# Routing stage of a fused transformer kernel: order of the staggered turns

### Which function is being tuned?

```python
x = x + _L0_attn_a_ref(_layernorm(x), ...)
x = x + _L0_ffn_ref(_layernorm(x), ...)
x = x + _L0_attn_b_ref(_layernorm(x), ...)
x = x + _L0_ffn_ref(_layernorm(x), ...)

def _L0_ffn_ref(x, Wr, Wg, Wu, Wd, Sg, Su, Sd):   # 8 experts, the best 2 of each token
    xt = x.reshape(T, H)
    scores = jax.nn.softmax(xt @ Wr, axis=-1)
    topk_w, topk_idx = jax.lax.top_k(scores, TOP_K)
    topk_w = topk_w / (topk_w.sum(axis=-1, keepdims=True) + EPS)
    g = jax.nn.silu(jnp.einsum('th,ehd->etd', xt, Wg))
    u = jnp.einsum('th,ehd->etd', xt, Wu)
    out_all = jnp.einsum('etd,edh->eth', g * u, Wd)
    gathered = out_all[topk_idx, tok, :]
    out = jnp.sum(gathered * topk_w[..., None], axis=1).reshape(B, S, H)
    shared = jax.nn.silu(x @ Sg) * (x @ Su) @ Sd
    return out + shared
```

### Which lines change?

The order of the calls in the routing stage is altered on every engine, and the waits with it. TensorE makes the logits one sequence ahead and the transposes two ahead; the prefix counts (`place_tensor`) stand before the way down of the sequence before. VectorE begins a turn with the logits of the turn before, makes the statistics three ahead, and does places ahead of gates, with the addition to x (`shared_add_vector`) behind both. ScalarE normalises two ahead, GpSimd makes the reciprocal deviations three ahead. The gate and the up products of the shared expert are functions of their own. Two pairs of small products on VectorE (128x32 each) become one instruction each with a broadcast operand. The last six turns are written out instead of two. The diff, cut to its core:

```diff
--- before.py
+++ after.py
@@ -716,16 +716,16 @@
             return x_sb[:, bass.ds(t, 1), :].rearrange("p o d -> p (o d)")
 
         def route_pairs(eng, batch):
-            batch(0, 0, 0, 0, 2)
-            batch(1, 1, 1, 0, 2)
-            with eng.Fori(0, (SEQS - 4) // PAY_RING) as i:
+            batch(0, 0, 0, 0, 3)
+            batch(1, 1, 1, 0, 3)
+            with eng.Fori(0, (SEQS - 4) // PAY_RING - 1) as i:
                 for k in range(2, 2 + PAY_RING):
-                    batch(PAY_RING * i + k, k % 2, k % PAY_RING, i + k // PAY_RING, 2)
-            batch(SEQS - 2, 0, PAY_RING - 2, PAY_USES - 1, 1)
-            batch(SEQS - 1, 1, PAY_RING - 1, PAY_USES - 1, 0)
-
-        def next_slot(slot, use):
-            return (slot + 1) % PAY_RING, use + (slot + 1) // PAY_RING
+                    batch(PAY_RING * i + k, k % 2, k % PAY_RING, i + k // PAY_RING, 3)
+            for b in range(SEQS - 6, SEQS):
+                batch(b, b % 2, b % PAY_RING, b // PAY_RING, min(SEQS - 1 - b, 3))
+
+        def slot_after(slot, use, n):
+            return (slot + n) % PAY_RING, use + (slot + n) // PAY_RING
 
         def route_stats_vector(dve, f, b, par):
             z = fs
@@ -742,6 +742,8 @@
 
         def route_rstd_gpsimd(pool, f, b, par):
             z = fs
+            if not (isinstance(b, int) and b < 2):
+                pool.wait_ge(z["f_xn"], f * SEQS + b - 1)
             pool.wait_ge(z["f_eps"], f * SEQS + b + 1)
             pool.tensor_tensor(rstd[par][:, :], var_eps[:, :], half_neg[:, :], ALU.pow).then_inc(z["f_rstd"], 1)
 
@@ -855,19 +857,18 @@
         def gates_vector(dve, f, b):
             z = fs
             n = (f * SEQS + b) * R_STEPS
-            dve.wait_ge(z["r_step"], n + 11)
-            for k in range(TOPK):
-                last = dve.tensor_tensor(picked[:, k, :, :], pick[:, k, :, :], score[:, :, :], ALU.mult)
-            last.then_inc(z["r_step"], 1)
-            dve.wait_ge(z["r_step"], n + 12)
+            dve.tensor_tensor(picked[:, :, :, :], pick[:, :, :, :],
+                              score[:, :, :].rearrange("p (o t) e -> p o t e", o=1).to_broadcast([P, TOPK, QT, E]),
+                              ALU.mult).then_inc(z["r_step"], 1)
+            dve.wait_ge(z["r_step"], n + 14)
             dve.tensor_reduce(gate2[:, :, :], picked[:, :, :, :], AX.X, ALU.add).then_inc(z["r_step"], 1)
-            dve.wait_ge(z["r_step"], n + 13)
+            dve.wait_ge(z["r_step"], n + 15)
             dve.tensor_tensor(r_sum[:, :], gate2[:, 0, :], gate2[:, 1, :], ALU.add).then_inc(z["r_step"], 1)
-            dve.wait_ge(z["r_step"], n + 14)
+            dve.wait_ge(z["r_step"], n + 16)
             dve.tensor_scalar(r_max[:, :], r_sum[:, :], ROUTE_EPS, None, ALU.add).then_inc(z["r_step"], 1)
-            dve.wait_ge(z["r_step"], n + 15)
+            dve.wait_ge(z["r_step"], n + 17)
             dve.reciprocal(r_one[:, :], r_max[:, :]).then_inc(z["r_step"], 1)
-            dve.wait_ge(z["r_step"], n + 16)
+            dve.wait_ge(z["r_step"], n + 18)
             dve.tensor_tensor(gates[:, bass.ds(b * QT, QT), :].rearrange("p t k -> p k t"), gate2[:, :, :],
                               r_one[:, :].rearrange("p (o t) -> p o t", o=1).to_broadcast([P, TOPK, QT]),
                               ALU.mult).then_inc(z["gated"], 1)
@@ -876,7 +877,7 @@
             z = fs
             pe.wait_ge(z["chosen"], f * SEQS + b + 1)
             if not (isinstance(b, int) and b == 0):
-                pe.wait_ge(z["r_step"], (f * SEQS + b) * R_STEPS)
+                pe.wait_ge(z["r_step"], (f * SEQS + b - 1) * R_STEPS + 13)
             flat = chosen[:, :, :].rearrange("p t e -> p (t e)")
             pe.matmul(bank[5][:, 0:QT * E], tri_bf[:, :], flat, start=True, stop=False, skip_group_check=True)
             for t in range(QT):
@@ -894,12 +895,11 @@
             dve.tensor_tensor(pos[:, :, :], bank[5][:, 0:QT * E].rearrange("p (t e) -> p t e", t=QT),
                               run[:, :].rearrange("p (o e) -> p o e", o=1).to_broadcast([P, QT, E]),
                               ALU.add).then_inc(z["r_step"], 1)
-            dve.wait_ge(z["r_step"], n + 17)
-            dve.wait_ge(z["gated"], f * SEQS + b + 1)
+            dve.wait_ge(z["r_step"], n + 12)
             dve.tensor_tensor(run[:, :], bank[5][:, QT * E:(QT + 1) * E], run[:, :], ALU.add).then_inc(z["r_step"], 1)
-            for k in range(TOPK):
-                last = dve.tensor_tensor(picked[:, k, :, :], pick[:, k, :, :], pos[:, :, :], ALU.mult)
-            last.then_inc(z["placed"], 1)
+            dve.tensor_tensor(picked[:, :, :, :], pick[:, :, :, :],
+                              pos[:, :, :].rearrange("p (o t) e -> p o t e", o=1).to_broadcast([P, TOPK, QT, E]),
+                              ALU.mult).then_inc(z["placed"], 1)
             dve.wait_ge(z["placed"], f * SEQS + b + 1)
             dve.tensor_reduce(pos_f[:, :, :], picked[:, :, :, :], AX.X, ALU.add).then_inc(z["pos_sum"], 1)
             dve.wait_ge(z["pos_sum"], f * SEQS + b + 1)
@@ -917,17 +917,20 @@
                         out_offset=bass.IndirectOffsetOnAxis(ap=pos_i[slot][:, k, t:t + 1], axis=0),
                         in_=pay[slot][:, t, k, :], in_offset=None).then_inc(z[f"pay_out{slot}"], 16)
 
-        def shared_tensor(pe, f, b, par, k):
+        def shared_gate_tensor(pe, f, b, par, k):
             z, m = fs, (f * SEQS + b) * FC + k
             c = slice(k * P, (k + 1) * P)
-            g, u = w_gu_h[:, 0, :], w_gu_l[:, 0, :]
+            pe.wait_ge(z["f_lo"], f * SEQS + b + 1)
             if not (isinstance(b, int) and b == 0):
                 pe.wait_ge(z["silu_done"], m - 1)
-            mm3(pe, bank[k][:, :], g[:, c], u[:, c], xh[par][:, :], xl[par][:, :]).then_inc(z["gate_mm"], 1)
+            mm3(pe, bank[k][:, :], w_gu_h[:, 0, c], w_gu_l[:, 0, c], xh[par][:, :], xl[par][:, :]).then_inc(z["gate_mm"], 1)
+
+        def shared_up_tensor(pe, f, b, par, k):
+            z, m = fs, (f * SEQS + b) * FC + k
+            c = slice(F + k * P, F + (k + 1) * P)
             if not (isinstance(b, int) and b == 0):
                 pe.wait_ge(z["hid_done"], m - 1)
-            c = slice(F + k * P, F + (k + 1) * P)
-            mm3(pe, bank[2 + k][:, :], g[:, c], u[:, c], xh[par][:, :], xl[par][:, :]).then_inc(z["up_mm"], 1)
+            mm3(pe, bank[2 + k][:, :], w_gu_h[:, 0, c], w_gu_l[:, 0, c], xh[par][:, :], xl[par][:, :]).then_inc(z["up_mm"], 1)
 
         def shared_silu_scalar(act, f, b, k):
             z, m = fs, (f * SEQS + b) * FC + k
@@ -979,7 +982,7 @@
         def table_vector(dve, f):
             z = fs
             nth = iota_f[:, :].rearrange("p (c o) -> p c o", o=1).to_broadcast([P, 2, E])
-            dve.wait_ge(z["r_step"], (f + 1) * SEQS * R_STEPS)
+            dve.wait_ge(z["gated"], (f + 1) * SEQS)
             dve.tensor_copy(run_i[:, :], run[:, :]).then_inc(z["run_done"], 1)
             dve.tensor_tensor(t_cnt[:, :], run[:, :], ecap[:, :], ALU.subtract).then_inc(z["t_step"], 1)
             dve.wait_ge(z["t_step"], f * T_STEPS + 1)
@@ -1297,60 +1300,68 @@
 
         def ffn_tensor(pe, f, ph):
             def batch(b, par, slot, use, left):
-                logits_tensor(pe, f, b, par)
+                for k in range(FC):
+                    shared_gate_tensor(pe, f, b, par, k)
+                for k in range(FC):
+                    shared_up_tensor(pe, f, b, par, k)
+                if left:
+                    logits_tensor(pe, f, b + 1, 1 - par)
+                if left > 1:
+                    route_turn_tensor(pe, f, b + 2, (slot + 2) % PAY_RING)
+                place_tensor(pe, f, b)
                 if has_before(b):
                     shared_down_tensor(pe, f, b - 1)
-                shared_tensor(pe, f, b, par, 0)
-                shared_tensor(pe, f, b, par, 1)
-                if left:
-                    route_turn_tensor(pe, f, b + 1, (slot + 1) % PAY_RING)
-                place_tensor(pe, f, b)
             pe.wait_ge(s["x_done"], ph * SEQS)
             route_turn_tensor(pe, f, 0, 0)
+            logits_tensor(pe, f, 0, 0)
+            route_turn_tensor(pe, f, 1, 1)
             route_pairs(pe, batch)
             shared_down_tensor(pe, f, SEQS - 1)
             moe_tensor(pe, f)
 
         def ffn_scalar(act, f, ph):
             def batch(b, par, slot, use, left):
-                if left:
-                    route_norm_scalar(act, f, b + 1, 1 - par, (slot + 1) % PAY_RING)
                 route_scalar(act, f, b)
-                shared_silu_scalar(act, f, b, 0)
-                shared_silu_scalar(act, f, b, 1)
-                if left:
-                    route_hi_scalar(act, f, b + 1, 1 - par)
-                shared_hi_scalar(act, f, b, 0)
-                shared_hi_scalar(act, f, b, 1)
-                if left:
-                    route_copy_scalar(act, f, b + 1, (slot + 1) % PAY_RING)
-            route_norm_scalar(act, f, 0, 0, 0)
-            route_hi_scalar(act, f, 0, 0)
```

(53 more changed lines are left out.)

### Where does the old version spend its time?

One profiled execution on the slowest core, in us unless ns is written; L12 is line 12 of the kernel. 1 busy time (PEld: TensorE's weight loads), 2 busy tenths in 40 slices (PEclk: granted clock), 3 DMA queues, 4 the chain that ended last, 5 costly groups with the idle time before them and its releaser, 6 DMA issues.

```text
span 3452.8 us, 76721 instructions
## 1 busy us (share of the span) xinstructions
PE 2764.7 (80%) x25424; PEld 2186.0 (63%) x25425; DVE 2294.2 (66%) x6119; ACT 1642.3 (48%) x4206; POOL 615.1 (18%) x666
## 2 busy tenths in 40 slices
PE   3999889898899877779927888788888886777991
PEld 3777777777777766668824555555555556666881
DVE  2677666676776756646657877777777776664665
ACT  2777777677777744435512322322322324443550
POOL 0000000000000035546620000000000004454661
PEclk9999999999999976669966877877878876667995
DMA  5111111121111110012230000000000000002225
GB/s 139 41 47 47 48 46 41 40 49 47 47 48 38 38 37 33 32 49 83 81 117 1 1 2 2 2 2 2 2 2 2 2 1 26 30 31 57 81 83 152
DMA packets 139350, 140.56 MB, mean 41 GB/s; under 512 B 30413, under 2 KB 105426, under 8 KB 138865
## 3 DMA queue, kind: packets, MB, share of 16 engines
q1 hardware_dynamic: 122096, 101.80, 11.6%
q0 software_dynamic: 16896, 34.12, 2.9%
HBM read 45.98 MB, written 40.54 MB: 25 GB/s over the span
## 4 chain that ended last, share of the span: by engine, by line
PE 63%; DVE 11%; ACT 9%; issue 9%; DMA 3%; SPq 3%; DVEq 1%; ACTq 0%; POOL 0%; POOLq 0%
PE psum L1427 5%; PE psum L458 5%; PE psum L427 5%; PE psum L493 4%; PE psum L1488 3%; PE psum L304 3%; ACT probs L447 3%; PE psum L305 3%; PE psum L306 3%; PE psum L1135 2%; PE psum L1109 2%; PE psum L1416 2%; DVE neg_max L436 2%; PE psum L1417 2%; PE psum L1418 2%
## 5 line engine op out<-in xcount | busy, mean ns | idle before, releaser
L447 ACT ACTIVATE probs<-psum,neg_max 128x512 f32<-128x512 f32 (+3 forms) x1024 | 539.5, 538 | 249.8 <-DVE neg_max L436 246.4
L436 DVE TENSOR_REDUCE neg_max<-psum 128x1 f32<-128x512 f32 (+3 forms) x1024 | 456.8, 482 | 55.8 <-PE psum L428 26.0
L427 PE MATMUL psum<-ls,qs 96*128 96x512 f32 (+3 forms) x1024 | 383.0, 399 | 115.0 <-ACT probs L447 100.3
L458 PE MATMUL psum<-ident,probs 128*128 128x128 f32 x2560 | 430.3, 284 | 2.8 <-ACT probs L447 0.8
L427 PEld LDWEIGHTS psum<-ls,qs 96*128 96x128 f32 x1024 | 199.2, 195 | 220.0 <-ACT probs L447 160.6
L477 DVE COPY probs_t<-psum 128x512 f32<-128x512 f32 (+1 forms) x384 | 230.1, 599 | 152.1 <-PE psum L458 145.1
L325 POOL TENSOR_TENSOR rstd<-var_eps,half_neg 128x4 f32<-128x4 f32 x32 | 34.2, 1070 | 1527.6 <-DVE var_eps L321 1527.6
L1248 POOL DMA_INDIRECT y_tok<-yb,xb x272 | 267.3, 983 | 205.8 <-issue 116.7
L915 POOL DMA_INDIRECT x_slot<-pay,pos_i x256 | 255.3, 997 | 273.1 <-DVE pos_i L906 192.8
L458 PEld LDWEIGHTS psum<-ident,probs 128*128 128x128 f32 x2560 | 275.3, 144 | 26.4 <-ACT probs_t L473 10.6
L428 PE MATMUL psum<-causal_r,ident_r 128*128 128x128 f32 x1024 | 236.6, 243 | 0.0
(11 more groups left out here) (293 smaller groups left out, 6805.2 us busy)
## 6 DMA issues: line engine op xcount, KB each, us to landing
qs<-q_h SPq DMA_DIRECT2D x512, 64.0 KB, 2.0
xb<-x_slot SPq DMA_DIRECT2D x272, 66.0 KB, 1.8
qs<-q_l SPq DMA_DIRECT2D x256, 64.0 KB, 2.0
y<-y_tok SPq DMA_DIRECT2D x32, 512.0 KB, 3.7
y_tok<-yb,xb POOLq DMA_INDIRECT x272
x_sb<-in_x SPq DMA_DIRECT2D x16, 256.0 KB, 5.3
x_slot<-pay,pos_i POOLq DMA_INDIRECT x256, 2.3
out<-x_sb SPq DMA_DIRECT2D x16, 256.0 KB, 3.0
```

The source lines that it names most:

```text
L427: pe.matmul(o[:, at:at + n], q, ls[par][0:3 * LD, 0:n], start=(at == 0), stop=False, skip_group_check=True)
L436: last = dve.tensor_reduce(neg_max[:, par, h, qt:qt + 1], bank[u % 3][:, at:at + (qt + 1) * P], AX.X, ALU.max, negate=True)
L447: last = act.activation(probs[:, u % 3, c], bank[u % 3][:, c], ACT.Exp, bias=neg_max[:, par, h, qt:qt + 1], accum_out=row_sum[:, par, h, q ...
L458: last = pe.transpose(bank[3 + u % 2][:, c:c + P], probs[:, u % 3, c:c + P], ident[:, :])
```

### What were the times without the change?

| what | value |
|---|---|
| time, median of 3 runs | 3450.69 us (3448.76 to 3455.26) |
| profiled execution, its time | 3454.59 us |
| profiled execution, its span | 3452.8 us |
| TensorE matmul busy | 2764.7 us, 80% |
| VectorE busy | 2294.2 us, 66% |
| ScalarE busy | 1642.3 us, 48% |
| GpSimd busy | 615.1 us, 18% |
| mean granted TensorE clock | 0.845 of full speed |

### Faster or slower?

| | before | after |
|---|---|---|
| time, median of 8 runs each on one chip | 3449.72 us (3441.92 to 3456.04) | 3281.75 us (3274.15 to 3288.61) |
| span of the profiled execution | 3452.8 us | 3282.3 us |
| VectorE busy | 2294.2 us, 66% | 2282.7 us, 70% |
| mean granted TensorE clock | 0.845 | 0.865 |

The account below looks back on a forecast made before the run. The prediction took a ring of handovers to bound each routing turn. Saving 4.7 us over 15 turns gives 70 us a stage, less 7; two stages save 126 us, so about 3327 us, range 3303 to 3372.

Parts of the forecast that it names:

- ring of handovers: Routing stage: low part, logits, exponential, ranking, silu, product, positions, next low part bind each turn of 17.1 us; no engine fills it.
- the term of the sum for the turn: Routing stage: a turn of 12.4 us, 4.7 less, which over 15 turns is 70 us in a stage.
- the term for the ends of a stage: Each routing stage: 7 us given back for first positions coming later and the table at the end.
- VectorE's 12.3: Routing turn: VectorE needs at most 12.3 us without its waits.
- TensorE's 12.7: Routing turn: TensorE needs 12.7 us without its waits, at a granted clock of 0.67.
- the addition behind the way down would cost little: VectorE's routing turn: places, gates and part of its turn fill most of the way down's about 5 us.
- The strongest way to slower: Routing turn: addition in series with way down, 12.3 and 5 us add to 17.3, about 3471 us; slower, chance 0.04.
- The payload buffers: Routing stage: refilled two turns after their scatter instead of three, they may hold VectorE back: turn 14 us, about 3372 us.
- what remains is the longest engine: Routing turn after the change: the longest engine sets it, TensorE's 12.7 us unless it gets more clock.

### Why was the prediction too small?

The direction was right, and so was the core of the mechanism: the old turn was a ring of handovers in which no engine was full, and the change breaks it. The links were in part others than predicted. The ring was said to run through exponential, ranking and silu; the chain of waits before runs through logits, the way down (5.2 us), gate and up (4.6 us), products, gates, places and low parts. The prediction had the way down only as a cost that the late addition might wait for, and not as a link that the change takes out.

The main cause of the 168 us is that the two routing stages shrink from 553.9 to 394.9 us in the profiled runs, as a turn falls from 17.3 to 11.7 us. Two cuts make this together. The staggering takes the next sequence's low part and logits out from behind VectorE's products, gates and places: by itself, with the merged products, it brings 105 us (3341.64 us, with the way down ahead of the prefix counts again and the addition ahead of the products). Moving the way down behind the prefix counts lets it run beside VectorE's products, gates and places instead of ahead of gate and up: by itself, with the late addition, it brings 81 us (3365.76 us, in the order of before otherwise). The sum is 186 and the whole 168, so they overlap by a tenth.

The size was off, 168 us measured where 124 were forecast, and the time fell below the range of 3303 to 3372 us. The step that failed is the term of the sum for the turn, 12.4 us (4.7 less than before) where 11.7 (5.6 less) was measured; the term for the ends of a stage was too large as well:

- "I estimate a turn of 12.4 us" was taken from what the engines need without their waits, 12.7 us for TensorE, at most 12.3 for VectorE, 11.1 for GpSimd. The turn came out at 11.7. VectorE's 12.3 was a bound that left out part of its waits. In the 205 us of the kernel before from which it was taken, two more waits of VectorE stand, 9.1 us together or 0.8 a turn:

```profile
DVE hid L943 <- PE psum L306: 8.0, 13, 2.0
...
DVE x_sb L976 <- PE psum L969: 1.1, 1, 1.1
```

In the turn from 1382.62 to 1394.43 us of the kernel after VectorE works for 11.1 us and waits for 0.7. TensorE's 12.7 was at a granted clock of 0.67; in the stretch from 1290 to 1400 us the clock was 0.66 before and 0.74 after, and TensorE is busy for 10.6 us of a turn after (99.65 of 110 us), so its work shrank. With 30 turns, and 17.3 instead of 17.1 us before, this is (17.3 - 11.7 - 4.7) x 30 = 27 us of the 44 that are missing.
- "I give back 7" us a stage for a later start and a longer end. In the first stage the first positions come 1.5 us later after the counts are filled (17.4 us, 15.9 before), and the end, from the last positions to the table, grew by 2.5 us (2.15 to 4.61 us): 4.0 us. In the second stage 4.8 us were lost (15 turns became 87.5 us shorter, the stage 82.7). Against 7 each that is 5 us more.
- The other 11.5 us of difference between the profiled runs lie outside the routing stages: 2.2 ahead of the first, 5.7 between them, 3.6 behind the second. Nothing there was changed. The part between the stages took 1345.4 us before and 1339.7 after, and from 1335.9 to 1341.9 in the profiles of the six kernels of the experiments, two of which are the kernel before but for a few calls in the routing stage; so most of these 5.7 us probably belong to the one execution that was profiled before. No run settles it: from lowest to highest the runs of either kernel spread over 14 us.

The other points. That the addition behind the way down would cost little holds: VectorE waits there for 8.6 us in 150. It holds by its place alone: with the addition put back ahead of the products, and TensorE's order kept, that wait is 4.3 us in each turn and the kernel takes 3387.03 us. The strongest way to slower, addition and way down in series, is thus a true danger that this change steers clear of. It was priced too high, 17.3 us a turn where 14.9 were measured, and even so that kernel was 61 us faster than its kernel before (3448.0 us). The payload buffers, refilled a turn earlier, hold nothing back: VectorE does not wait for them from 1290 to 1440 us.

That "what remains is the longest engine" holds for a part of the turns only. In 11 of the 32 turns the chain of waits stays on VectorE, through products, places and gates. In 13 it is a new ring, which the prediction did not have: ranking, prefix counts, way down (about 4.6 us), high part of the shared expert on ScalarE, two more copies, a table load of 1.28 us, exponential, ranking. Its wait is new: ScalarE stands 4.3 us in nearly every turn for the way down, since the high part has one buffer. In a few more turns the chain goes by way of the way down and the addition on VectorE. Leaving out VectorE's gates (1.3 us a turn) gave 3273.01 us, and leaving out GpSimd's power as well (1.04 us a turn) 3264.14 us: 9 us each, where an engine that alone set every turn would have given about 40 and 30. So no engine is the floor by itself: VectorE's work (11.1 us), GpSimd's stream (eight scatters 1.26 us apart and 1.04 us of power, 11.1 us) and the ring (11.9 us in one turn) lie within a microsecond of each other. That the ring sets the turn where it is on the chain is read from the chain and was not shown by cutting it.

### What carries over to other kernels?

Where every engine waits a little in each turn, follow the chain of waits through one turn, from an instruction to its next self, and ask of each piece whether it needs the one before it or only stands behind it in program order. Move such a piece on both sides of the handover: here the prefix counts ahead of the way down and the late addition were worth 60 us together, and the prefix counts cost 45 us without the late addition. Look at the chain again after the cut, over many turns and not one: here one engine's own work and a shorter ring took the place of the old ring by turns, and work taken out of one engine paid only in the turns in which that engine was on the chain. A tile with a single buffer, for which its writer in the next turn waits, is the next place to look; that was not tried here.

### What did the runs show of the hardware?

TensorE's granted clock stayed low in a stage where TensorE hardly stopped. From 1290 to 1400 us, after (stretch; us; busy PE, PEld, DVE, ACT, POOL; clock; DMA share; GB/s):

```profile
1290.00:1400.00 110.00, 99.65 (x584) 87.61 (x582) 96.81 (x379) 71.77 (x124) 83.51 (x83) 0.74 0.14 46
```

It is busy for 91% of the stretch at a clock of 0.74, and with the gates left out for 94% (103.90 us of the same stretch) at 0.72. The expert blocks of the kernel before, 1540 to 1560 us, run at 1.00 with 94%:

```profile
1540.00:1560.00 20.00, 18.82 (x128) 16.33 (x126) 12.15 (x25) 11.07 (x25) 11.81 (x12) 1.00 0.28 78
```

Within one way down of the kernel after, from 1380.16 us on, the steps of the matmuls in the chain of waits are 0.11 us up to 1381.14 us and 0.21 us from 1381.32 us on, which are the two levels, 2.4 and 1.2 GHz; the gap ahead of it, before the prefix counts, was 0.20 us. A way down takes 2.9 us at the higher level (in the kernel of before with only the way down and the addition moved), about 4.6 us here, and 5.2 us a turn earlier at the lower level alone (1367.48 to 1372.64 us), and it stands in the ring. What lowers the clock in this stage no run tells apart.

A function table switch on ScalarE cost 1.28 us in the ring: the load began 0.02 us after the copy ahead of it, and the exponential 0.01 us after the load. The load does not wait for the input of the exponential behind it: in one turn of the kernel before it began at 1479.90 us, while VectorE made that input from 1480.95 to 1481.14 us, and the exponential started at 1481.19 us.
